# Two batches side by side on the partitions in the small transposes, token layers and gate of the last stage

### What is the reference?

```python
sx = einsum('bsh,ndh->bnsd', x, hl_w) + hl_b
q, k, v = ...                                   # per head (and expert), from sx
att = softmax(einsum('bnesd,bntd->bnest', q, k) * 4 + causal)
out = einsum('bnest,bntd->bnesd', att, v)       # 0 where sx == 0
gs = softmax(out . gate_w + gate_b)             # over the experts
mixed = sum over experts of out * gs
f_n = layernorm(mixed + resid)                  # per head; fx = f_n by heads
hx = where(fx == 0, 0, relu(where(fx == 0, 0, fx @ fc1_w.T + fc1_b)))
hx = where(fx == 0, 0, hx @ fc2_w.T + fc2_b)    # the two token layers, 16x16 per head
fout = layernorm(hx + fx)
fg = softmax(fout @ fgate_w.T)                  # one share per head
result = h + fout * fg
```

### What does the change do?

In groups of four batches, batches 0 and 1 (and 2 and 3) now stand side by side on the partitions: one transpose takes two batches, 128 columns of `xs`, `f` or `hx`, so the transposed tiles are 128 partitions x 256 columns. The weights of both token layers and of the gate hold their block twice on the diagonal. The projection `hlw` has two forms, one for the batches on partitions 0 to 63 and one for those on 64 to 127, with zeros for the other half, and is two matmuls of 256 columns that write every other 128-column block. The second layer's bias, before a 65th row of `hT`, is a matmul of its own, 32 rows of ones against a table whose first row holds the bias, to which the products are added in PSUM. The weights grow by 516 f32 values on each partition of the weights' area, and are loaded with the others before the pooling stage.

```diff
-         ... ("hlw", TN, (P,)), ... ("fc1", TN, (TN,)), ("fc1b", TN, (1,)), ("fc2", TN + 1, (TN,)), ("fgate", TN, (4,)), ...
+         ... ("hlw", P, (2, P)), ... ("fc1", P, (P,)), ("fc1b", P, (1,)), ("fc2", P, (P,)), ("fc2b", 32, (2 * P,)), ("fgate", P, (8,)), ...
...
-        xT, sxT = tmp("xT", [D, BANK]), tmp("sxT", [P, BANK])
+        TWO = 2 * P
+        NP = GB // 2
+        xT, sxT = tmp("xT", [P, TWO]), tmp("sxT", [P, BANK])
...
-        fT, hr, hxT = (tmp(n, [D, BANK]) for n in ("fT", "hr", "hxT"))
-        hT = tmp("hT", [D + 1, BANK])
+        fT, hr, hT, hxT = (tmp(n, [P, TWO]) for n in ("fT", "hr", "hT", "hxT"))
+        ones = tmp("ones", [HP, P])
...
+            def pair(t, p):
+                return t[:, 2 * p:2 * p + 2, :].rearrange("p b d -> p (b d)")
...
-                    for b in range(GB):
-                        m = pe.transpose(pM[0:D, b * P:(b + 1) * P], xs[:, b, :], ident[:, :])
+                    for p in range(NP):
+                        m = pe.transpose(pM[:, p * P:(p + 1) * P], pair(xs, p), ident[:, :])
...
-                        m = pe.matmul(pM[:, :], hlw[:, :], xT[:, :], start=True, stop=True)
+                        for h in range(2):
+                            m = pe.matmul(pM[:, :].rearrange("p (q h s) -> p q h s", h=2, s=P)[:, :, h, :], hlw[:, h, :],
+                                          xT[:, :].rearrange("p (q s) -> p q s", s=P), start=True, stop=True)
...
                 if k == X1:
-                    for b in range(GB):
-                        m = pe.transpose(pM[0:D, b * P:(b + 1) * P], f[hp][:, b, :], ident[:, :])
+                    for p in range(NP):
+                        m = pe.transpose(pM[:, p * P:(p + 1) * P], pair(f[hp], p), ident[:, :])
                 elif k == X2:
-                    m = pe.matmul(pM[0:D, :], fc1[:, :], fT[:, :], start=True, stop=True)
+                    m = pe.matmul(pM[:, 0:TWO], fc1[:, :], fT[:, :], start=True, stop=True)
                 elif k == X3:
-                    for b in range(GB):
-                        m = pe.matmul(pM[:, b * D:(b + 1) * D], hT[:, b * P:(b + 1) * P], fc2[:, :], start=True, stop=True)
+                    pe.matmul(pM[:, 0:TWO], ones[:, :], fc2b[:, :], start=True, stop=False)
+                    for p in range(NP):
+                        m = pe.matmul(pM[:, p * P:(p + 1) * P], hT[:, p * P:(p + 1) * P], fc2[:, :], start=False, stop=(p == NP - 1))
                 else:
-                    for b in range(GB):
-                        m = pe.transpose(pM[0:D, b * P:(b + 1) * P], hx[hp][:, b, :], ident[:, :])
+                    for p in range(NP):
+                        m = pe.transpose(pM[:, p * P:(p + 1) * P], pair(hx[hp], p), ident[:, :])
...
-                    for b in range(GB):
-                        m = pe.matmul(pG[:, GATE + b * NH:GATE + (b + 1) * NH], hxT[:, b * P:(b + 1) * P], fgate[:, :], start=True, stop=True)
+                    for p in range(NP):
+                        m = pe.matmul(pG[:, GATE + p * 2 * NH:GATE + (p + 1) * 2 * NH], hxT[:, p * P:(p + 1) * P], fgate[:, :], start=True, stop=True)
...
-                    act.activation(xT[:, :], pM[0:D, :], ACT.Copy).then_inc(s_qev, 1)
+                    act.activation(xT[:, :], pM[:, 0:TWO], ACT.Copy).then_inc(s_qev, 1)
...
-                        act.activation(hr[:, :], pM[0:D, :], ACT.Relu, bias=fc1b[:, 0:1]).then_inc(s_tev, 1)
+                        act.activation(hr[:, :], pM[:, 0:TWO], ACT.Relu, bias=fc1b[:, 0:1]).then_inc(s_tev, 1)
...
-                chain(s_tx, h * XL + 1, dve.scalar_tensor_tensor(hT[0:D, :], fT[:, :], 0.0, hr[:, :], ALU.not_equal, ALU.mult))
+                chain(s_tx, h * XL + 1, dve.scalar_tensor_tensor(hT[:, :], fT[:, :], 0.0, hr[:, :], ALU.not_equal, ALU.mult))
```

More of the change, by code:

```diff
@@ L74 @@
 LATER = (("ident", P, (P,)), ("upto", P, (P,)), ("before", P, (P,)), ("centre", P, (P,)), ("iota", P, (TN + 1,)),
-         ("n4", P, (2,)), ("wqk", TN, (4, P)), ("vo", P, (4, TN)), ("msel", P, (2, P)), ("masks", P, (8, P)), ("hlw", TN, (P,)),
+         ("n4", P, (2,)), ("wqk", TN, (4, P)), ("vo", P, (4, TN)), ("msel", P, (2, P)), ("masks", P, (8, P)), ("hlw", P, (2, P)),
          ("hlb_col", P, (1,)), ("hlb", P, (TN,)), ("ffv", P, (P,)), ("ffq", P, (5, P)), ("selg", P, (4, 84)),
-         ("gateb", P, (16,)), ("fc1", TN, (TN,)), ("fc1b", TN, (1,)), ("fc2", TN + 1, (TN,)),
-         ("fgate", TN, (4,)), ("lng", P, (16,)), ("lnb", P, (16,)), ("fng", P, (16,)), ("fnb", P, (16,)))
+         ("gateb", P, (16,)), ("fc1", P, (P,)), ("fc1b", P, (1,)), ("fc2", P, (P,)), ("fc2b", 32, (2 * P,)),
+         ("fgate", P, (8,)), ("lng", P, (16,)), ("lnb", P, (16,)), ("fng", P, (16,)), ("fnb", P, (16,)))
 BROADCAST = ("mlp_b3", "hlb", "gateb", "lng", "lnb", "fng", "fnb")
@@ L1356, in mix_phase @@
         lng, lnb, fng, fnb = (wts[n] for n in ("lng", "lnb", "fng", "fnb"))
-        fc1, fc1b, fc2, fgate = (wts[n] for n in ("fc1", "fc1b", "fc2", "fgate"))
+        fc1, fc1b, fc2, fc2b, fgate = (wts[n] for n in ("fc1", "fc1b", "fc2", "fc2b", "fgate"))
         eye = tmp("eye", [P, P], BF16)
@@ L1524, in _ @@
             wts.wait(pe)
-            pe.wait_ge(s_prep, 3)
+            pe.wait_ge(s_prep, 5)
             def mask(table, n):
@@ L1557, in _ @@
             for n in range(NH):
-                m = pe.matmul(pM[:, n * DH:(n + 1) * DH], xT[:, n * P:(n + 1) * P], hlw[:, n * HP:n * HP + DH], start=True, stop=True)
+                m = pe.matmul(pM[:, n * DH:(n + 1) * DH], xT[:, n // 2 * P:(n // 2 + 1) * P], hlw[:, n % 2, n * HP:n * HP + DH], start=True, stop=True)
             m.then_inc(s_res, 1)
@@ L1695, in through_pM @@
                         ge(act, s_tx, (h - 1) * XL + 1)
-                        act.activation(fT[:, :], pM[0:D, :], ACT.Copy).then_inc(s_tev, 1)
+                        act.activation(fT[:, :], pM[:, 0:TWO], ACT.Copy).then_inc(s_tev, 1)
                     elif k == X2:
-                        act.activation(hr[:, :], pM[0:D, :], ACT.Relu, bias=fc1b[:, 0:1]).then_inc(s_tev, 1)
+                        act.activation(hr[:, :], pM[:, 0:TWO], ACT.Relu, bias=fc1b[:, 0:1]).then_inc(s_tev, 1)
                     elif k == X3:
@@ L1702, in through_pM @@
                     else:
-                        act.activation(hxT[:, :], pM[0:D, :], ACT.Copy).then_inc(s_tev, 1)
+                        act.activation(hxT[:, :], pM[:, 0:TWO], ACT.Copy).then_inc(s_tev, 1)
             def body(it, r, has):
@@ L1760, in _ @@
             dve.memset(epsc[:, :], 1e-8)
-            dve.memset(hT[D:D + 1, :], 1.0)
+            dve.memset(ones[:, :], 1.0).then_inc(s_prep, 1)
             dve.wait_ge(s_prep, 4)
@@ L2014, in host_inputs @@
     one = np.arange(NH) * 32 + DH
-    out["hlw"] = np.zeros((D, P), dtype=f32)
-    out["hlw"][:, at] = ffn["hl_w"].transpose(2, 0, 1).reshape(D, D)
+    out["hlw"] = np.zeros((P, 2, P), dtype=f32)
+    for h in range(2):
+        out["hlw"][h * D:(h + 1) * D, h, at] = ffn["hl_w"].transpose(2, 0, 1).reshape(D, D)
     out["hlb_col"] = np.zeros((P, 1), dtype=f32)
@@ L2039, in host_inputs @@
     for n in ("fc1", "fc2"):
[L2040 to L2043, removed]
+        out[n] = heads(np.broadcast_to(ffn[n + "_w"].T, (2 * NH, DH, DH)))
+    out["fc1b"] = np.tile(ffn["fc1_b"], 2 * NH).reshape(P, 1)
+    out["fc2b"] = np.zeros((32, 2 * P), dtype=f32)
+    out["fc2b"][0, :] = np.tile(ffn["fc2_b"], 4 * NH)
+    out["fgate"] = heads(np.broadcast_to(ffn["fgate_w"].T, (2, D, NH)))
     return {k: np.ascontiguousarray(v) for k, v in out.items()}
```

### Where does the old version spend its time?

The page is one execution under the profiler, slowest core; times in us unless marked ns, Lnnn a source line. Parts: engine busy times, 40 slices in busy tenths (PEclk is TensorE's granted clock), DMA queues, the critical chain, the costliest instruction groups (busy, mean ns, idle before and its releaser), DMA issues. The chain is left out here.

```text
span 2265.0 us, 48322 instructions
## 1 busy us (share of the span) xinstructions
PE 2022.6 (89%) x18131; PEld 1350.4 (60%) x18131; DVE 1243.2 (55%) x2010; ACT 1075.5 (47%) x2528; POOL 614.2 (27%) x1292
## 2 busy tenths in 40 slices
PE   3999999999999879998849999996699999899985
PEld 2777777777777658886625555553244454545443
DVE  4666666656665445553442333334356777676675
ACT  1565556555566433332224444443245555555544
POOL 1334434344433200001902333332000112121223
PEclk8999999999999979998658999998699999999995
DMA  2000000000000010000000000000000000000000
GB/s 77 20 10 11 12 17 9 10 10 19 10 0 1 1 35 1 0 0 1 1 0 1 2 0 0 0 1 1 1 2 1 2 4 5 3 7 2 5 4 14
DMA packets 16936, 16.98 MB, mean 7 GB/s; under 512 B 11550, under 2 KB 13406, under 8 KB 16798
## 3 DMA queue, kind: packets, MB, share of 16 engines
q1 hardware_dynamic: 16798, 15.19, 2.3%
HBM read 13.09 MB, written 2.10 MB: 7 GB/s over the span
## 5 line engine op out<-in xcount | busy, mean ns | idle before, releaser
L461 PE MATMUL pc<-cv_h,cv_ws 128*128 128x512 f32 x2112 | 558.0, 410 | 10.3 <-POOL cv_h L337 10.2
L461 PEld LDWEIGHTS pc<-cv_h,cv_ws 128*128 128x128 f32 x2112 | 387.6, 192 | 110.0 <-POOL cv_h L334 9.6
L638 DVE SCALAR_TENSOR_TENSOR cv_h<-pa,cv_h 128x512 fp32r<-128x512 f32 x256 | 164.7, 684 | 39.9 <-ACT cv_h L526 39.9
L1885 DVE TENSOR_REDUCE mx_mx<-mx_pS 128x8 f32<-128x1024 f32 x128 | 150.8, 1220 | 63.3 <-PE mx_pS L1610 61.3
L805 PE MATMUL ml_p<-ml_z1s,ml_w2s 128*128 128x512 f32 x768 | 180.3, 394 | 0.0
L805 PEld LDWEIGHTS ml_p<-ml_z1s,ml_w2s 128*128 128x128 f32 x768 | 144.3, 189 | 30.0
L526 ACT ACTIVATE cv_h<-pa 128x512 fp32r<-128x512 f32 x256 | 138.0, 589 | 49.2 <-PE pa L415 32.4
L540 ACT ACTIVATE tok<-pt 128x128 f32<-128x128 f32 x448 | 118.0, 280 | 80.6 <-PE pt L427 80.6
L320 POOL CAST cv_h<-cv_h 128x508 fp32r<-128x508 f32 x64 | 38.9, 607 | 415.5 <-DVE cv_h L638 415.5
L1740 ACT ACTIVATE mx_exT<-mx_pS 128x1024 f32<-128x1024 f32 x128 | 124.0, 1021 | 48.3 <-PE mx_pS L1625 48.1
L533 ACT ACTIVATE tok<-pc,cv_bc 128x512 f32<-128x512 f32 x112 | 77.2, 689 | 118.3 <-PE pc L461 118.3
(11 more groups left out here) (273 smaller groups left out, 4029.2 us busy)
## 6 DMA issues: line engine op xcount, KB each, us to landing
cv_xw<-x SPq DMA_DIRECT2D x16, 512.0 KB, 3.5
out<-tok SPq DMA_DIRECT2D x16, 128.0 KB, 2.0
weights<-mlp_w SPq DMA_DIRECT2D x1, 1024.0 KB, 7.5
feat<-w SPq DMA_DIRECT2D x1, 512.0 KB, 5.8
feat<-w SPq DMA_DIRECT2D x2, 256.0 KB, 6.4
weights<-masks SPq DMA_DIRECT2D x1, 512.0 KB
weights<-ffq SPq DMA_DIRECT2D x1, 320.0 KB
weights<-mlp_w SPq DMA_DIRECT2D x1, 256.0 KB, 5.0
```

The costliest lines, as they stand in the source:

```text
L461: m = pe.matmul(pc[:, b, :], ws[:, a, first_tap[kind] + k, :], src[k][:, c], start=(at == 0), stop=(at == total - 1))
L638: dve.scalar_tensor_tensor(phases0(buf, LO, q), windows0(q), 0.0, phases0(buf, HI, q).bitcast(F32), ALU.max, ALU.subtract).then_inc(s_a0fr ...
L1885: dve.tensor_reduce(mx[:, :, :].rearrange("p e (n c) -> p n e c", c=HP)[:, ns, :, DH], pS[:, ns, :].rearrange("p n (e t) -> p n e t", e=NE ...
```

### What were the times without the change?

| what | value |
|---|---|
| time, median of 3 runs | 2263.34 us (2257.06 to 2266.88) |
| time of the profiled execution | 2267.53 us |
| its span in the trace | 2265.0 us |
| busy: PE, PEld, DVE, ACT, POOL | 2022.6, 1350.4, 1243.2, 1075.5, 614.2 us |
| last stage, first piece (KX) to the last token transposes (X4) | 1596.4 to 2256.3 us |
| one group of four batches, from one gate (L1647) to the next, 1901.17 to 1938.18 | 37.0 us |
| waits of PE for the exponentials (L1740), 1820 to 2150 us | 14.3 us, 40 times, 0.5 at most |

### What happened to the run time?

Change in run time: -0.79%.

| | median | lowest to highest | ratio to before (95% interval) |
|---|---|---|---|
| before | 2264.27 us | 2257.06 to 2270.69, 8 runs | |
| after | 2247.2 us | 2242.05 to 2251.49, 8 runs | 0.9921 (0.9909 to 0.9933) |

The kernel is faster by 17.1 us, 0.8%; the forecast was 29 us. The execution profiled after took 2242.05 us (span 2240.3 us), the shortest of its runs, so the two traces lie 24.7 us apart. PE is busy for 1988.9 us (before 2022.6), ACT for 1058.7 (1075.5), DVE for 1240.0 (1243.2).

A forecast was written before the change was run, and what follows sets the result against it. TensorE's queue was taken to bound the last stage: 16 x 1.94 = 31 us, plus 1 to 2 in the drain, less weight load and exponential waits, about 29 us saved (1.3%). Predicted 2234 us, range 2222 to 2250.

The forecast's parts named there:

- TensorE sets the pace, so time taken from it is span: Last stage: TensorE's queue runs without gaps apart from short exponential waits; VectorE's maximum ends well before the transposed scores waiting for it.
- The terms of the sum: Last stage, per group of four batches: pieces 0.49 + 0.75 + 0.50 = 1.74 us, with the shorter wait 1.94 us.
- gate: Last stage, TensorE: eight short instructions become four per group, 0.98 us to about 0.49.
- three transposes: Last stage, TensorE: each of three sets of four transposes becomes two, saving about 0.25 us each per group.
- first layer: Last stage, TensorE: first token layer moves 256 columns in place of 512, 1.00 us to about 0.50 per group.
- second layer: Last stage, TensorE: saves nothing, losing half its eight instructions but gaining a 256-column bias matmul as long as that half.
- The wait for the masked hidden tile: Ahead of the second layer: 0.35 us wait loses 0.2 us as VectorE's 683 ns operation goes near 487 ns.
- 1 to 2 us in the drain: Drain at the end: shorter ScalarE evictions count only there, 1 to 2 us in all.
- its deductions: Taken off the sum: 1 to 2 us for weight load if exposed, a little for steps that then meet the exponentials.
- the larger weight load: Before pooling: a quarter megabyte more of weights costs 1 to 2 us if its load is exposed.
- The rival: Last stage: that chain sets the step, freed TensorE time becomes waits, about 2265 us; within 0.5% had chance 0.10.

### Why was the prediction right in its direction and range, and too large in size?

Main cause of the outcome: TensorE's queue in the last stage got shorter, worth 32.9 us where no loop jumps back (2261.16 to 2228.26 us with the stage's loop written out before and after), and the loop's jumps took part of that back, because they became slow: three of 5.1 to 5.2 us after against one of 4.1 us before. By the times the loop costs 2247.2 - 2228.26 = 18.9 us after and 2264.27 - 2261.16 = 3.1 us before, which takes 15.8 of the 32.9 us and leaves the measured 17.1. By the traces of the last stage it costs 14.1 us after and 4.4 before, which takes 9.7 of 32.3 us. Executions of one kernel lie up to 14 us apart, so medians of 4 to 10 of them can well differ from single traces by that much; that the loop took some 10 us is shown, that it took all of the 15.8 is not.

- "TensorE sets the pace, so time taken from it is span": right. From one gate to the next a group of four batches took 35.1 us (1894.16 to 1929.30) in place of 37.0. With the saved transposes, first-layer matmuls and gate matmuls issued twice again, 18.6 of the 32.9 us came back, although ScalarE and VectorE kept their shorter operations.
- The terms of the sum, by distance between starts: gate 0.51 us saved (forecast 0.49), three transposes 0.18 to 0.22 each (0.25), first layer 0.43 (0.50). The second layer was said to save nothing and lost 0.23 us, 1.01 to 1.24. So the pieces gave 1.34 us of the 1.74 forecast. The wait for the masked hidden tile gave 0.26 (0.2). Not forecast: the expert selection, the projection and the mask next to the changed pieces gave about 0.1 us each or less, 0.35 together. With the stage's loop written out a group took 36.91 us before and 34.96 after, 1.95 saved against 1.94 forecast: errors that cancelled.
- "1 to 2 us in the drain" beside the pieces: with the loop written out the drain gave 8.2 us and the steps 24.1, together 32.3 us against the 32 to 33 us of the sum before its deductions. The 1 to 2 us for the larger weight load can't be read: the stage's first transposes of maxima start anywhere from 1617.6 to 1627.6 us in six traces of the two kernels and their variants, with no order by kernel.
- The step that failed is one that the sum took for granted without a term: that the loop around the pieces costs the same before and after. The loop's body on TensorE is 1824 instructions before and 1784 after, 7.1 and 7.0 blocks of 16 KB. After the change nine blocks were fetched again in each of the three rounds behind a jump, TensorE stood still for some 4 us at the first, and each jump cost 5.1 to 5.2 us; before, only the middle one of these rounds fetched anything and the three jumps cost 0, 4.1 and 0 us (the step behind the third was 0.9 us longer without a stop or a fetch, at half clock). Moving the loop of the kernel after by 32 semaphore increments, placed ahead of the stage, left the work as it was, fetched nothing in these rounds and took 2232.55 us, 31.7 us under the kernel before. Moving the loop of the kernel before by 192 made all three jumps slow (9.2, 5.4 and 5.3 us).
- The Trainium skill, Runtime: NRT & Kernel Launch, section Instruction fetch mechanics, says that instructions arrive in blocks of 16 KiB and that a taken branch whose target is no longer held forces a fetch before execution can go on. The traces agree: packets of 16 KB behind each slow jump (nine, 0.15 MB) and none behind the fast ones. The same section of the Trainium skill gives TensorE 2048 instructions and elsewhere a window of two blocks. Here, with the loop moved by 32 increments, a body of 1784 instructions ran three more rounds of 70 us without a 16 KB packet, which fits the first and not the second.
- The rival, that the chain of scores, maximum, transposed scores and exponential already sets the step, fell: TensorE's waits for exponentials from 1820 to 2150 us were 14.3 us before and 16.9 us in the kernel after with its loop moved by the 32 increments, a loss of 2.6 us.

Left open: why the middle jump of the kernel before misses while the others hit, and by which rule a block is given up; that the end of the loop must not lie deep in one more block is an argument from few positions, not a measured rule. Also open are the 6 us between the two figures for the loop's share. Of the 4.3 us between the kernel after with the loop moved (2232.55) and the one written out (2228.26), 1.5 are the increments; their last stages took 603.6 and 603.3 us, so the rest lies ahead of the stage and can be the spread of executions.

### What carries over to other kernels?

When a change adds or removes instructions in or ahead of a hardware loop of about this size (here 7.0 to 7.1 blocks of 16 KB), compare the step behind each jump with its like and the instruction packets of each round before judging the change; 32 idle increments were worth 14.7 us here, nearly as much as the change. The length of a queue piece is best read as the distance from its start to the next start: forecast that way, no piece that was to get shorter was off by more than 0.07 us. Measure an added matmul as a piece of its own: the bias matmul took 0.59 us and the four instructions left of the second layer 0.65, against 1.01 for the eight before, so an even trade became a loss of 0.23 us.

### What did the runs show of the hardware?

The stop at a jump has a tail. Behind it TensorE's granted clock is low for some microseconds. Busy time by stretch at the first jump, kernel after (the clock is the third number from the end): ahead of it, behind the stop, and after that.

```profile
1880.00:1885.00 5.00, 5.00 (x54) 2.93 (x50) 3.12 (x8) 3.33 (x6) 0.00 (x0) 1.00 0.02 5
...
1890.10:1894.10 4.00, 4.00 (x47) 1.95 (x42) 2.18 (x2) 0.38 (x1) 0.00 (x0) 0.57 0.02 4
1894.10:1898.00 3.90, 3.90 (x45) 2.47 (x41) 1.76 (x6) 1.21 (x3) 0.38 (x1) 1.00 0.00 0
```

The clock fell from full speed to a mean of 0.57 for 4.0 us after two gaps of 1.77 and 2.27 us, so for most of that stretch it was at 1.2 and not 2.4 GHz: the scores and value products there took 0.6 and 0.7 us longer. In the kernel before with its loop moved by 192 increments the same stretch was longer at the first jump, which cost 9.2 us where the other two cost 5.4 and 5.3:

```profile
1930.80:1941.90 11.10, 11.10 (x55) 5.44 (x54) 3.92 (x7) 1.80 (x4) 2.40 (x2) 0.50 0.01 1
```

For 11.1 us TensorE was busy without a gap at half clock. The clock also fell where TensorE had not stopped and nothing was fetched. In the kernel before, about 10 us behind its third jump:

```profile
2050.00:2056.00 6.00, 6.00 (x86) 3.78 (x78) 4.20 (x8) 1.47 (x5) 1.30 (x2) 1.00 0.00 0
2057.00:2059.00 2.00, 2.00 (x12) 0.72 (x5) 0.00 (x0) 0.61 (x1) 1.82 (x2) 0.50 0.00 0
```

TensorE was busy all through these windows, and the transposed scores there took 2.04 us in place of 1.14; from 2094 to 2097 us they took 2.09. What brought these two falls about is not shown.

Fetching by itself did not slow TensorE. With the loop written out the kernel after fetched seven blocks of 16 KB from 1880 to 1955 us, and its groups took 34.96 us; with the loop moved by 32 increments it fetched none in such a stretch, and they took 35.0 us.

A semaphore increment on TensorE is not free: 192 of them in a row took 29.6 us (1595.27 to 1624.83), 0.15 us each.
